# Four of batch 1's scan inputs through scaled, transposed copies; four diagonals written by DMA through DRAM

**Trace summary.** How to read it: one execution, slowest core, us unless ns; L and a number is a source line. 1 busy time by engine, 2 the same in 40 slices (tenths; PEclk the granted TensorE clock), 3 DMA queues, 4 the chain that set the end, 5 groups by cost and what they waited for, 6 DMA issues and landing times.

```text
span 88.7 us, 1410 instructions; the slowest of 8 cores (87.1 to 88.7 us)
## 1 busy us (share of the span) xinstructions
PE 81.1 (91%) x482; PEld 68.9 (78%) x482; DVE 66.4 (75%) x108; ACT 64.2 (72%) x142; POOL 56.3 (63%) x53
## 2 busy tenths in 40 slices
PE   5969799979999999999999999999998999589980
PEld 5939545637569999998899979999996877389730
DVE  4287895867939689999969994969697634699860
ACT  2385977698999999999999999419950713655150
POOL 6317999209992887999996889497969000041630
PEclk9999988887578888888888888888888888888888
DMA  1889994001389730000000000000000000000003
GB/s 12 265 169 269 341 283 73 0 0 24 60 211 268 212 133 0 0 0 0 7 4 0 0 0 0 0 7 0 0 0 0 0 0 0 0 0 7 0 0 118
DMA packets 2631, 5.47 MB, mean 62 GB/s; under 512 B 432, under 2 KB 1344, under 8 KB 2496
## 3 DMA queue, kind: packets, MB, share of 16 engines
q1 hardware_dynamic: 2336, 4.98, 21.2%
q10 hardware_dynamic: 288, 0.39, 1.3%
HBM read 5.10 MB, written 0.28 MB: 61 GB/s over the span
## 4 chain that ended last, share of the span: by engine, by line
PE 84%; DVE 4%; DMA 4%; ACT 3%; issue 2%; DVEq 0%
PE psum L341 19%; PE psum L326 17%; PE psum L330 10%; PE psum L356 6%; PE psum L477 5%; DMA xin<-x 4%; PE psum L394 3%; PE psum L560 3%; PE psum L400 3%; PE psum L406 3%; PE psum L537 2%; PE psum L386 2%; PE psum L434 2%; PE psum L352 2%; PE psum L410 1%
## 5 line engine op out<-in xcount | busy, mean ns | idle before, releaser
L1073 POOL TENSOR_TENSOR state<-state,c_rep 128x1024 f32<-128x1024 f32 (+1 forms) x17 | 34.7, 2055 | 6.9 <-DVE state L878 6.8
L878 DVE TENSOR_TENSOR_SCAN state<-decay,psum 128x1024 f32<-128x1024 f32 (+1 forms) x13 | 25.2, 1953 | 5.3 <-PE psum L326 4.2
L646 ACT ACTIVATE decay<-dt,A_neg 128x254 f32<-128x254 f32 x48 | 20.3, 499 | 0.0
L326 PE MATMUL psum<-diag_b,dtuT 128*128 128x128 f32 x112 | 20.1, 309 | 0.0
L326 PEld LDWEIGHTS psum<-diag_b,dtuT 128*128 128x128 f32 x112 | 18.2, 224 | 0.8 <-issue 0.8
L341 PE MATMUL psum<-ident,state 128*128 128x128 f32 x120 | 18.2, 305 | 0.0
L341 PEld LDWEIGHTS psum<-ident,state 128*128 128x128 f32 x120 | 16.2, 157 | 1.5 <-issue 1.3
L330 PE MATMUL psum<-ident,scan_in 128*128 128x128 f32 x64 | 14.7, 306 | 0.0
L590 ACT ACTIVATE scan_in<-dtuT,b_col 128x512 f32<-128x512 f32 x16 | 11.2, 715 | 3.1 <-PE psum L330 3.1
L878 DVE TENSOR_TENSOR_SCAN state<-tail_decay,psum 128x1024 f32<-128x1024 f32 (+1 forms) x5 | 9.2, 1848 | 1.6 <-PE psum L330 1.6
L330 PEld LDWEIGHTS psum<-ident,scan_in 128*128 128x128 f32 x64 | 9.4, 158 | 0.1
(11 more groups left out here) (137 smaller groups left out, 127.2 us busy)
## 6 DMA issues: line engine op xcount, KB each, us to landing
c_rep<-c_rows SPq DMA_DIRECT2D x1, 1152.0 KB, 12.0
w_gate<-gate_w SPq DMA_DIRECT2D x1, 512.0 KB, 8.5
w_out<-out_proj_w SPq DMA_DIRECT2D x1, 512.0 KB, 9.8
c_rep<-c_rows SPq DMA_DIRECT2D x1, 512.0 KB, 8.7
w_x<-x_proj_w SPq DMA_DIRECT2D x1, 320.0 KB, 7.0
w_hid<-hid_w ACTq DMA_DIRECT2D x1, 256.0 KB, 4.2
w_hid<-hid_w SPq DMA_DIRECT2D x1, 256.0 KB, 5.4
w_dt<-dt_proj_w SPq DMA_DIRECT2D x1, 256.0 KB, 7.3
```

The lines of the kernel that those rows point to most:

```text
L326: last = nc.tensor.matmul(to, dtuT[:, b, cols], diag_b[:, by_diagonal.index((n, b)), :], start=True, stop=True)
L646: nc.scalar.activation(to, dt[:, m, :].rearrange("p (b t) -> p b t", b=NB)[:, :, 1:T], ACT.Exp, scale=A_neg[:, m, n:n + 1]).then_inc(decay ...
L878: nc.vector.tensor_tensor_scan(unit_states(k), by.rearrange("p c t -> p (c t)"), source, 0.0, ALU.mult, ALU.add).then_inc(scan_ok, 1)
L1073: nc.gpsimd.tensor_tensor(s, s, cs, ALU.mult).then_inc(prod_ok, 1)
```

**Timings so far.**

- Median of three runs, us: 90.77 (90.14 to 91.1)
- The profiled execution: its own time, us: 90.53
- its span on the slowest core, us: 88.7 (cores 87.1 to 88.7)
- Busy, us: TensorE matmul: 81.1 (91%)
- weight load: 68.9 (78%)
- VectorE: 66.4 (75%)
- ScalarE: 64.2 (72%)
- GpSimd: 56.3 (63%)
- Chain that ended last: TensorE 84%, VectorE 4%, DMA 4%, ScalarE 3%
- TensorE busy in each 5 us stretch from 30 to 65 us: 5.00 us, granted clock 0.81

**Computes.**

```python
u = silu(causal_conv(x_norm @ in_proj_w[hidden half]) + conv_b)
dt_in, B, C = split(u @ x_proj_w, [128, 144])         # B and C: 16 states for each token
dt = softplus(dt_in @ dt_proj_w + dt_proj_b)          # 512 channels
A = -exp(A_log)
for t in range(128):                                  # for each of the 16 states n
    state[:, n] = state[:, n] * exp(dt[t] * A[:, n]) + dt[t] * u[t] * B[t, n]
    y[t] = sum over n of state[:, n] * C[t, n]
out = ((y + u * D) * silu(gate)) @ out_proj_w
```

**Patch.** Batch 1's inputs of states 6, 7, 9 and 10 now come from copies of `dtuT` that VectorE scales by B (`scaled_copy`, into the space of tensors that are no longer used), and TensorE transposes them. The other diagonals that VectorE made, (state 5, batch 1), (8, 0), (8, 1) and (11, 1), are now built in DRAM: a tensor there is filled with zeros, B's rows are written element by element onto its diagonals, and it is read back in two loads. B's rows go to DRAM together with C's. The load of C's rows of states 7 to 15 is split in two, and both parts are issued behind the diagonals' loads.

```diff
--- before.py
+++ after.py
@@ -44,6 +44,7 @@
 BY_BATCH = 4
 SUM_LAG = 5
 BOTH_BY_DIAGONAL = (8,)
+COPIES_ON_VECTOR = (6, 7, 9, 10)
 
 
 def build_decoder(nc, x, ctxT, hid_w, gate_w, x_proj_w, dt_proj_w, out_proj_w, ffn_wT, ffn_b, vectors, out):
@@ -84,10 +85,13 @@
 
     diags_act = [(1, 0), (1, 1)]
     diags_pool = [(2, 0), (2, 1), (3, 1), (4, 1)]
-    diags_dve = [(n, b) for n in range(5, NSTATE - BY_BATCH) for b in range(NB) if b == 1 or n in BOTH_BY_DIAGONAL]
-    by_diagonal = diags_act + diags_pool + diags_dve
+    by_dve = [(n, 1) for n in COPIES_ON_VECTOR]
+    diags_dma = [(n, b) for n in range(5, NSTATE - BY_BATCH) for b in range(NB)
+                 if n in BOTH_BY_DIAGONAL and b == 0 or b == 1 and (n, b) not in by_dve]
+    DIAG_CHUNKS = [(0, 1), (1, len(diags_dma))]
+    by_diagonal = diags_act + diags_pool + diags_dma
     assert sorted(by_diagonal) == [(n, b) for n in range(1, NSTATE - BY_BATCH) for b in range(NB)
-                                   if n < SPLIT or b == 1 or n in BOTH_BY_DIAGONAL]
+                                   if (n < SPLIT or b == 1 or n in BOTH_BY_DIAGONAL) and (n, b) not in by_dve]
     by_act = [(n, 0) for n in range(SPLIT, NSTATE - BY_BATCH) if n not in BOTH_BY_DIAGONAL]
     by_act += [(n, b) for b in range(NB) for n in range(NSTATE - BY_BATCH, NSTATE)]
 
@@ -111,6 +115,7 @@
         ident = sb("ident", [P, P])
         one_row = sb("one_row", [2 * NSTATE, 2, P])
         ones = sb("ones", [P, P])
+        zeros = sb("zeros", [P, P])
         w_hid = sb("w_hid", [P, MT, CT, P])
         w_gate = sb("w_gate", [P, CT, INTER])
         w_x = sb("w_x", [P, MT, RANK + 2 * NSTATE])
@@ -167,6 +172,9 @@
         z = sb("z", [P, MT, TOK])
         x3T = sb("x3T", [P, CT, TOK])
         x2_neg = conv[:, 2:4, :]
+        scan_in_dve = [w_hid[:, m:m + 2].rearrange("p m c t -> p (m c t)") for m in (0, 2)] + [w_dt[:, :]]
+        scan_in_dve += [w_x[:, :, :].rearrange("p m r -> p (m r)")[:, 0:INTER]]
+        scan_in_dve += [conv[:, m:m + 2, :].rearrange("p m t -> p (m t)") for m in (0, 2)]
 
 
         vT = sb("vT", [P, NB, CT, T])
@@ -198,13 +206,17 @@
         k_upd = [psum[:, 2 + b, HID:2 * HID] for b in range(NB)]
         kv_upd = [psum[:, 2, b * HID:(b + 1) * HID] for b in range(NB)]
 
-        c_dram = nc.dram_tensor("c_rows", (NSTATE, TOK), F32, kind="Internal").ap()
+        bc_dram = nc.dram_tensor("bc_rows", (2 * NSTATE, TOK), F32, kind="Internal").ap()
+        c_dram = bc_dram[NSTATE:2 * NSTATE, :]
+        diag_dram = nc.dram_tensor("diagonals", (len(diags_dma), P * P), F32, kind="Internal").ap()
 
         ld = {k: sem("ld_" + k) for k in ("x0", "x1", "vec", "w_hid0", "w_hid1", "w_gate", "w_x", "w_dt", "w_ffn", "w_out",
                                            "ffn_b", "ctx")}
-        C_CHUNKS = [(1, 2), (2, 3), (3, 7), (7, NSTATE)]
+        C_CHUNKS = [(1, 2), (2, 3), (3, 7), (7, 10), (10, NSTATE)]
         ld_c = [sem(f"ld_c{i}") for i in range(len(C_CHUNKS))]
         c_stored, out_stored = sem("c_stored"), sem("out_stored")
+        zeros_ok, zeros_stored, diag_stored = sem("zeros_ok"), sem("zeros_stored"), sem("diag_stored")
+        ld_diag = [sem(f"ld_diag{i}") for i in range(len(DIAG_CHUNKS))]
         ident_ok, consts_ok, a_ok = sem("ident_ok"), sem("consts_ok"), sem("a_ok")
         tern_sum, tern_total, tern_scale, tern_ok = sem("tern_sum"), sem("tern_total"), sem("tern_scale"), sem("tern_ok")
         wkv_w_ok, bonus_ok, upd_ok, fade_ok = sem("wkv_w_ok"), sem("bonus_ok"), sem("upd_ok"), sem("fade_ok")
@@ -225,8 +237,8 @@
         w_pair_ok = sem("w_pair_ok")
         w_mean, w_cen_ok, key_tr, ratio_ok = sem("w_mean"), sem("w_cen_ok"), sem("key_tr"), sem("ratio_ok")
         gate_mm, gate_ok = sem("gate_mm"), sem("gate_ok")
-        in_early, in_act = sem("in_early"), sem("in_act")
-        diag_act, diag_pool, diag_dve = sem("diag_act"), sem("diag_pool"), sem("diag_dve")
+        in_early, in_act, in_dve = sem("in_early"), sem("in_act"), sem("in_dve")
+        diag_act, diag_pool = sem("diag_act"), sem("diag_pool")
         decay_ok, ring_ok, scan_ok, prod_ok, sum_ok = (sem("decay_ok"), sem("ring_ok"), sem("scan_ok"), sem("prod_ok"),
                                                        sem("sum_ok"))
         prod_dve, tail_sum = sem("prod_dve"), [sem(f"tail_sum{b}") for b in range(NB)]
@@ -287,12 +299,38 @@
             sp.dma_start(vT[:, :, :, :], ctxT).then_inc(ld["ctx"], 16)
             sp.dma_start(ffn_bias[:, :], ffn_b.rearrange("(a n) -> a n", a=1).broadcast_to((P, HID))).then_inc(ld["ffn_b"], 16)
 
-            sp.wait_ge(bc_ok, 1)
-            sp.dma_start(c_dram, bcT[NSTATE:2 * NSTATE, :]).then_inc(c_stored, 16)
-            sp.wait_ge(c_stored, 16)
-            for i, (n0, n1) in enumerate(C_CHUNKS):
+            sp.wait_ge(zeros_ok, 1)
+            zero_rows = zeros[:, :].rearrange("p (a t) -> p a t", a=1).broadcast_to((P, len(diags_dma), P))
+            sp.dma_start(diag_dram.rearrange("n (p t) -> p n t", p=P), zero_rows).then_inc(zeros_stored, 16)
+
+            def c_rows(i):
+                n0, n1 = C_CHUNKS[i]
                 rows = c_dram[n0:n1, :].rearrange("(a n) t -> a n t", a=1)
                 sp.dma_start(c_rep[:, n0:n1, :], rows.broadcast_to((P, n1 - n0, TOK))).then_inc(ld_c[i], 16)
+
+            def b_on_diagonals(i, n, b):
+
+                on_diagonal = diag_dram[i:i + 1, 0:P * P:P + 1].rearrange("n t -> t n")
+                sp.dma_start(on_diagonal, bc_dram[n:n + 1, b * T:(b + 1) * T].rearrange("n t -> t n"),
+                             allow_slow_non_contiguous=True).then_inc(diag_stored, 16)
+
+            sp.wait_ge(bc_ok, 1)
+            sp.dma_start(bc_dram, bcT[:, :]).then_inc(c_stored, 16)
+            sp.wait_ge(zeros_stored, 16)
+            sp.wait_ge(c_stored, 16)
+            c_rows(0)
+            c_rows(1)
+            for i, (n, b) in enumerate(diags_dma):
+                b_on_diagonals(i, n, b)
+                if i == 0:
+                    c_rows(2)
+            sp.wait_ge(diag_stored, 16 * len(diags_dma))
+            for i, (j0, j1) in enumerate(DIAG_CHUNKS):
+                at = len(diags_act) + len(diags_pool)
+                sp.dma_start(diag_b[:, at + j0:at + j1, :],
+                             diag_dram[j0:j1, :].rearrange("n (p t) -> p n t", p=P)).then_inc(ld_diag[i], 16)
+            c_rows(3)
+            c_rows(4)
             for b in range(NB):
                 sp.wait_ge(out_ok, b + 1)
                 sp.dma_start(out[b], outb[:, b, :]).then_inc(out_stored, 16)
@@ -322,8 +360,12 @@
                         elif (n, b) in diags_pool:
                             pe.wait_ge(diag_pool, diags_pool.index((n, b)) + 1)
                         else:
-                            pe.wait_ge(diag_dve, diags_dve.index((n, b)) + 1)
+                            chunk = max(i for i, (j0, _) in enumerate(DIAG_CHUNKS) if j0 <= diags_dma.index((n, b)))
+                            pe.wait_ge(ld_diag[chunk], 16)
                         last = nc.tensor.matmul(to, dtuT[:, b, cols], diag_b[:, by_diagonal.index((n, b)), :], start=True, stop=True)
+                    elif (n, b) in by_dve:
+                        pe.wait_ge(in_dve, by_dve.index((n, b)) + 1)
+                        last = nc.tensor.transpose(to, scan_in_dve[by_dve.index((n, b))][:, cols], ident[:, :])
                     else:
                         pe.wait_ge(in_act, by_act.index((n, b)) + 1)
                         opens_bank = k != UNITS - 3 or i % 4 == 0
@@ -776,6 +818,7 @@
 
             nc.vector.memset(ones[:, :], 1.0).then_inc(consts_ok, 1)
             nc.vector.memset(eps[:, :], LN_EPS).then_inc(consts_ok, 1)
+            nc.vector.memset(zeros[:, :], 0.0).then_inc(zeros_ok, 1)
             dve.wait_ge(consts_ok, 2)
             nc.vector.tensor_tensor_scan(steps[:, 0, :], ones[:, :], ones[:, :], 0.0, ALU.mult, ALU.add).then_inc(consts_ok, 1)
             dve.wait_ge(consts_ok, 3)
@@ -904,22 +947,19 @@
                 nc.vector.tensor_tensor(zT[:, b, cols], psum[:, b, cols], gate[:, b, cols], ALU.mult).then_inc(zT_ok, 1)
 
 
+            def scaled_copy(i):
+
+                n, b = by_dve[i]
+                dve.wait_ge(dtuT_ok, 2)
+                dve.wait_ge(b_ok, 1)
+                nc.vector.tensor_scalar(scan_in_dve[i], dtuT[:, b, :], b_col[:, b, n:n + 1], None, ALU.mult).then_inc(in_dve, 1)
+
             ahead = 0
             for k in range(RING_FROM, UNITS):
                 needed = max(n for n, _ in units[min(k + 1, UNITS - 1)])
-                while ahead < len(diags_dve) and diags_dve[ahead][0] <= needed:
-                    n, b = diags_dve[ahead]
-                    at = by_diagonal.index((n, b))
-                    dve.wait_ge(b_ok, 1)
-                    if (n, 1 - b) in diags_dve:
-                        both = ident[:, :].rearrange("p (a t) -> p a t", a=1).broadcast_to((P, NB, P))
```

(10 more changed lines are left out.)

**Forecast.** TensorE was taken to bound the kernel from 30 to 65 us. With 0.03 us from transposes and 0.18 us on waiting VectorE, it counted 0 to 0.2 us gained: likeliest 90.6 us, range 89.6 to 93.2.

**After the run.** The edit saved 0.79% of the run time.

| | before | after |
|---|---|---|
| Median of all runs, us | 90.77 (89.65 to 91.52, 19 runs) | 89.56 (88.56 to 90.1, 17 runs) |
| Ratio | | 0.9921, 95% interval 0.9884 to 0.9959 |
| Median span of the cores whose mean granted clock was 0.83 to 0.84, us | 87.5 (89 spans) | 86.3 (87 spans) |
| TensorE matmul: busy us, records | 81.1, 482 | 78.6, 466 |
| VectorE: busy us, records | 66.4, 108 | 66.7, 106 |

The kernel is a little faster. The ratio leaves out runs in which the cores of one die were disturbed or ran at another clock, and few runs of the changed kernel are left in it; the spans of cores at one clock use all runs and give 1.2 us, as the medians do. The spans of before in the table are from the runs beside the first four experiments. A span is the time from a core's first instruction to its last.

What follows compares the result with a forecast made beforehand.

Steps and rivals of the forecast that it cites:

- the gain of sixteen transposes: On TensorE, sixteen diagonal products that become transposes save 16 x 0.002 = 0.03 us.
- the bound of the whole stretch: TensorE is busy without a gap from 30 to 65 us, so a gain needs its work or waits cut.
- the balance: On VectorE, 2.06 us of diagonals leave and 1.88 us of copies come, 0.18 us less, while it waits for TensorE.
- The four scatters: DMA writes of single elements ahead of state 5's diagonal load, estimated at 1.5 us each, done by 32 us.
- the way to a slower kernel: Scatters take some 3 us each, state 5's diagonal lands near 40 us, TensorE stands still 3 to 4 us: 94 us.
- a tie: Likeliest outcome for the whole kernel: 90.6 us; chance of landing within 1% was 0.57.

Runs made afterwards that it cites:

- the first four experiments: Changed kernel with parts put back: copies alone 89.51 us; DRAM diagonals alone 90.82; copies for states 9 and 10 only 89.29; for states 6 and 7 only 90.59.

**Why the prediction was right in its range and wrong in its reason.**

**What made the kernel faster.** Each fp32 product with a diagonal is two TensorE instructions of about 0.133 us, and each transpose is one. Sixteen products became transposes, so TensorE has 466 matmul records instead of 482, and 16 x 0.133 = 2.13 us less work. On cores at one clock (a mean granted clock of 0.83 to 0.84) the median span was 86.3 us instead of 87.5. With the copies alone, and no diagonals through DRAM, it was the same 86.3 us; with the DRAM part alone it was 87.5 us, as before.

**The step that failed.** The prediction held that TensorE's work does not shrink, and set the gain of sixteen transposes at 0.03 us. It took a row of sixteen records, the fill of state 8, for sixteen products. That fill has four blocks and two batches, so eight products, two records each. The pitch of a record, 0.133 us, was right; its number per product was not counted. The rows of the alternating fill also said it: every `diag_b` row has x2, every `scan_in` row x1. By the Trainium skill, page "FP8 and Floating Point Precision", section "TensorE Precision Notes", true fp32 takes four passes through the array. This case's trace shows two records for a product, 0.27 us against 0.13 us for a transpose; how many passes either makes no run here shows.

**Why 0.8 to 0.9 us of the 2.13 us is lost.** The prediction called TensorE the bound of the whole stretch since it had no gap. That is so from state 8's fill on: the units of states 9 and 10 are twelve instructions of fill and eight of sums, 20 x 0.133 = 2.66 us (state 8's fill is sixteen), against VectorE's 2.4 us for a scan and a diagonal. In states 5 to 7 only four sums stand between two fills, 16 x 0.133 = 2.13 us. There VectorE, with scans back to back at 2.4 us, was the slower one, and TensorE had no gap only because it was still behind, working off earlier sums. Each fill waits for the scan two states back; on core 0 of before TensorE reached the fills of states 5, 6 and 7 (34.59, 36.71 and 38.84 us) 0.66, 0.41 and 0.10 us after those scans had ended (33.93, 36.30 and 38.74 us). At state 7's fill it had 0.1 us to win. In the changed kernel the start of this fill came 0.69 us later than the instructions ahead of it need, and TensorE stood another 0.25 us inside it, for the copy; 0.11 us of this was lost in that fill before too; the other 0.83 us is, within the reading, all that is missing. Tried apart, copies for states 9 and 10 alone shortened the stretch from state 3's scan to state 11's (21.89 us before, 20.57 us after) by 1.09 us, and copies for states 6 and 7 alone, with as many instructions fewer, by 0.08 us.

**VectorE.** The prediction set the copies at 0.469 us each and the balance at 0.18 us in VectorE's favour, with no gap to follow. They took 0.70, 0.46, 0.62 and 0.46 us on one core, 2.24 us for the 2.06 us of diagonals. And a gap did follow: TensorE waited 0.51 us for state 5's scan before state 7's fill. With TensorE transposing in all four states but VectorE making only 128-column diagonals as before, the stretch was 20.37 us and the wait 0.34 us; with the four copies and no DRAM part it was 20.70 us. The copies' length costs 0.33 us.

**The DMA route.** The prediction let state 5's diagonal, built in DRAM and loaded, land at 34 us, wanted by TensorE at 35.75 us in the core it looked at. On that core of the changed kernel it landed at 30.45 + 1.8 = 32.3 us and was wanted at 35.0 us; on another of the same clock it landed at 34.3 us and was taken at 34.87 us, with half a microsecond in hand. The four scatters, B's rows written element by element, were done at 30.45 us and at 31.5 us, against 32 us forecast. So the way to a slower kernel, a late diagonal, did not occur on the cores that set the time. It did occur on two of the others: the same run had cores at a granted clock of 1.00, and TensorE waited for the diagonal, 1.0 us on core 6 and 1.7 us on core 4. Core 4:

```profile
PE psum L365 <- DMA diag_b<-diagonals: 1.7, 1, 1.7
```

The two cores ended at 79.9 and 80.4 us, over 6 us ahead of the slowest, so their waits cost the kernel nothing.

**The number.** The forecast was a tie at 90.6 us, with 89.6 to 93.2. By the ratio, 0.9921, the time is 0.8% below 90.77 us, some 90.05 us, within 1% as forecast. The median of all runs, 89.56 us, is 1.3% lower and lies a hair below the range, and the cores at one clock put the gain at 1.2 us of 87.5. That the tie came out nearly right is luck: 2.13 us less work of TensorE was overlooked, and 0.8 to 0.9 us of it came to nothing through waits that were overlooked as well.

**What to carry to other kernels.**

Count the records of one operation before pricing it: divide a group's count by the operations in the source, since equal durations of one record hide that an fp32 product is two records and an fp32 transpose one. The Trainium skill, page "Perfetto Trace Analysis", section "Transposes", asks that logical transposes be done as transposes and not as a standard matmul. This case's trace agrees that the transpose is the cheaper of the two: a product with a diagonal, recast as a scaled copy and a transpose, took 0.13 us less of TensorE per block.

An engine without gaps can still be working off a backlog. Compare, unit by unit, the work of both engines that take turns: only where the busy one is the slower one does work taken from it reach the end, and here two of the four states gave 1.09 us of it and the other two, by themselves, 0.08 us. Compare also when TensorE reaches each operation with when its input was ready: where the time between the two shrinks from unit to unit (0.66, 0.41, 0.10 us here), its last value says how much there is to win.

**What the runs showed of the hardware.**

At a granted clock of 0.81 in this stretch, matmul records of 128 columns in fp32 followed each other every 0.13 us, products and transposes alike. Four scatters of 128 single elements within DRAM, queued with 0.77 MB of replicated rows, landed a median of 6.0 us after their issue on core 0 and were all done 9.5 us after the first was issued. On the two cores of the changed kernel that set the time, VectorE's copy of 128x512 took 0.46 us behind one scan, and 0.62 to 0.70 us by the record where two scans had run back to back before it. On three other cores of the same run (2, 5 and 7, at mean clocks of 0.96 to 0.98) the first copy took 3.26 us by the record, and TensorE waited 2.8 us for it. Both stand in the trace; why was not tried. In the kernel before and after alike, some cores kept a mean granted clock of 1.00 for the whole span while most had 0.82 to 0.84; at 1.00 the median spans were 80.15 us before (10 spans) and 79.7 us after (33 spans), so by these spans the change was worth under half as much with TensorE at its 2.4 GHz level (0.45 us against 1.2 us). The spans before are few and spread from 79.2 to 81.8 us, so this is a hint. Two things in the traces point the same way and were not told apart: records follow each other every 0.11 us there, so that even the units of states 9 and 10 would take 20 x 0.11 = 2.2 us (an estimate), less than VectorE's 2.4 us; and the late diagonal held TensorE up on both such cores of the profiled run.
